# Cross-attention scores from one 97-row k stack per pair of heads

## The diff under test

The two stacks become one, for a pair of heads: 32 rows of k_hi, 32 of k_lo, 32 of k_hi and the row of ones, 97 rows. A half of a tile is then four products of 128 columns, each a whole sum by itself, where it was four products of 256 columns. Each product still loads a tile of 128 columns of k as its weights. The stack of a group is filled by 12 transfers from 32 partitions instead of 6 from 64, with as many bytes; q takes 12 transfers instead of 6, with half the bytes.

```diff
-K_MOVES, Q_MOVES = 6 * 16, 6 * 16
+PR, ST = 2 * D, 6 * D
+K_MOVES, Q_MOVES = 12 * 16, 12 * 16
...
-        k_pair = sb("k_pair", [P, KC, 2, SP], F32R)
-        k_one = sb("k_one", [HR + 1, KC, 2, SP], F32R)
-        q_pair = [sb(f"q_pair{n}", [P, KC, 2, HB * TQ], F32R) for n in range(2)]
-        q_max = [sb(f"q_max{n}", [HR + 1, KC, 2, HB * TQ], F32R) for n in range(2)]
+        k_stack = sb("k_stack", [P, PAIRS, SP], F32R)
+        q_stack = [sb(f"q_stack{n}", [ST + 1, PAIRS, P], F32R) for n in range(2)]
...
-                for hf in range(2):
-                    rows = slice(hf * HR, (hf + 1) * HR)
-                    cols = slice(hf * HB * TQ, (hf + 1) * HB * TQ)
-                    move(sp, q_pair[c][0:HR, :, hf], q_hi[rows, :, cols], q_in)
-                    move(sp, q_pair[c][HR:P, :, hf], q_hi[rows, :, cols], q_in)
-                    move(sp, q_max[c][0:HR, :, hf], q_lo[rows], q_in)
+                for j in range(4):
+                    rows, pairs = slice(j * PR, (j + 1) * PR), slice(j, PAIRS, 4)
+                    wide, half = slice(j * P, (j + 1) * P), slice(j % 2 * P, (j % 2 + 1) * P)
+                    move(sp, q_stack[c][0:PR, pairs], q_hi[rows, :, wide], q_in)
+                    move(sp, q_stack[c][PR:2 * PR, pairs], q_hi[rows, :, wide], q_in)
+                    move(sp, q_stack[c][2 * PR:ST, pairs], q_lo[rows, :, half], q_in)
...
-                for hf in range(2):
-                    rows = slice(hf * HR, (hf + 1) * HR)
-                    move(sp, k_pair[0:HR, :, hf, cols], k_hi[gr % 2][rows, :, 0:n], k_in[gr])
-                    move(sp, k_pair[HR:P, :, hf, cols], k_lo[gr % 2][rows, :, 0:n], k_in[gr])
-                    move(sp, k_one[0:HR, :, hf, cols], k_hi[gr % 2][rows, :, 0:n], k_in[gr])
+                for j in range(4):
+                    rows, pairs = slice(j * PR, (j + 1) * PR), slice(j, PAIRS, 4)
+                    move(sp, k_stack[0:PR, pairs, cols], k_hi[gr % 2][rows, :, 0:n], k_in[gr])
+                    move(sp, k_stack[PR:2 * PR, pairs, cols], k_lo[gr % 2][rows, :, 0:n], k_in[gr])
+                    move(sp, k_stack[2 * PR:ST, pairs, cols], k_hi[gr % 2][rows, :, 0:n], k_in[gr])
...
-                for hf in range(2):
-                    o = s_ps[half % 3][0:r, hf * HB * TQ:(hf + 1) * HB * TQ]
-                    mm(o, k_pair[:, m, hf, cols], q_pair[c][:, m, hf], start=True, stop=False)
-                    ins = mm(o, k_one[:, m, hf, cols], q_max[c][:, m, hf], start=False, stop=True)
+                for j in range(4):
+                    q = 4 * m + j
+                    ins = mm(s_ps[half % 3][0:r, j * P:(j + 1) * P], k_stack[0:ST + 1, q, cols], q_stack[c][:, q],
+                             start=True, stop=True)
                 ins.then_inc(scores_ready, 1)
```

More of the change, by code:

```diff
@@ L312, in build @@
         made = [t[:, k] for t in (sv, so) for k in range(KC)]
-        flat_pair = k_pair[:].rearrange("p k h s -> p (k h s)").bitcast(F32)
+        flat_pair = k_stack[:].rearrange("p q s -> p (q s)").bitcast(F32)
         got = [[t[:, q * 4 * C:(q + 1) * 4 * C].rearrange("p (n c) -> p n c", c=C) for q in range(QUADS)]
@@ L435, in stack_q @@
                     sp.wait_ge(scores_ready, (b - 1) * TILES * 2)
-                for hf in range(2):
-                    rows = slice(hf * HR, (hf + 1) * HR)
-                    cols = slice(hf * HB * TQ, (hf + 1) * HB * TQ)
-                    move(sp, q_pair[c][0:HR, :, hf], q_hi[rows, :, cols], q_in)
-                    move(sp, q_pair[c][HR:P, :, hf], q_hi[rows, :, cols], q_in)
-                    move(sp, q_max[c][0:HR, :, hf], q_lo[rows], q_in)
+                for j in range(4):
[4 more added lines that the diff above has]
+                    move(sp, q_stack[c][2 * PR:ST, pairs], q_lo[rows, :, half], q_in)
             def stack_max(sp, b, c):
                 sp.wait_ge(max_rows_made, b + 1)
-                move(sp, q_max[c][HR:HR + 1].rearrange("o m h n -> o (m h n)").rearrange("o (q n) -> o q n", n=P),
-                     max_rows[:], max_in)
+                move(sp, q_stack[c][ST:ST + 1], max_rows[:], max_in)
             def stack_k(sp, b, gr, main):
@@ L655, in begin @@
                 s.activation(v_sb[:], ones[:, 0:1].to_broadcast(v_sb.shape), ACT.Copy).then_inc(ones_set, 1)
-                s.activation(k_one[HR:HR + 1].rearrange("o m h s -> o (m h s)"),
-                             ones[HR:HR + 1, 0:1].to_broadcast([1, KC * 2 * SP]),
-                             ACT.Copy).then_inc(ones_set, 1)
+                s.activation(k_stack[ST:ST + 1].rearrange("o q s -> o (q s)"),
+                             ones[ST:ST + 1, 0:1].to_broadcast([1, PAIRS * SP]), ACT.Copy).then_inc(ones_set, 1)
             def load_res(act, p):
```

## What the kernel has to compute

```python
# x = x + cross_attention(layernorm(x), ctx, ctx)
h, d = 16, 16
scale = d ** (-0.5)
qh = (q @ Wq.T + bq).reshape(b, t, h, d).transpose(0, 2, 1, 3)     # b=32, t=64
kh = (k @ Wk.T + bk).reshape(b, -1, h, d).transpose(0, 2, 1, 3)    # 1601 rows of context
vh = (v @ Wv.T + bv).reshape(b, -1, h, d).transpose(0, 2, 1, 3)
attn = jnp.einsum('bhtd,bhsd->bhts', qh, kh) * scale
attn = jax.nn.softmax(attn, axis=-1)
out = jnp.einsum('bhts,bhsd->bhtd', attn, vh)
# then self-attention (causal) and a mixture of 8 experts with top 2, both on the 64 tokens
```

## The kernel as it stood

| what | value |
|---|---|
| median of 3 runs | 1932.23 us (1929.27 to 1932.42) |
| the profiled execution, its time | 1928.05 us |
| its span in the trace | 1926.3 us |
| granted TensorE clock, share of full speed | 0.966 |
| TensorE matmul busy | 1773.2 us (92%), 24240 instructions |
| TensorE weight load busy | 1611.1 us (84%) |
| VectorE busy | 1096.9 us (57%) |
| ScalarE busy | 860.3 us (45%) |
| GpSimd busy | 693.3 us (36%) |
| SyncE queue (q1) | 192576 packets, 263.76 MB, 56.0% of 16 engines |
| first product of each score pair (k_pair) | x1664, busy 451.2 us, mean 296 ns |
| second product (k_one) | x1664, busy 431.1 us, mean 284 ns |

### Profiler output for the unedited kernel

The page is one execution under the profiler, slowest core; times in us unless marked ns, Lnnn a source line. Parts: engine busy times, 40 slices in busy tenths (PEclk is TensorE's granted clock), DMA queues, the critical chain, the costliest instruction groups (busy, mean ns, idle before and its releaser), DMA issues.

```text
span 1926.3 us, 57202 instructions
## 1 busy us (share of the span) xinstructions
PE 1773.2 (92%) x24240; PEld 1611.1 (84%) x24240; DVE 1096.9 (57%) x2412; ACT 860.3 (45%) x1615; POOL 693.3 (36%) x683
## 2 busy tenths in 40 slices
PE   6779999999999999999999999999999999997391
PEld 5768898989899898989999998989899998986171
DVE  4434565656557566656666575666565665653313
ACT  3334454445454455445445554554455454543020
POOL 4223334343434334342434334343434343321121
PEclk9989999999999999999999999999999999998596
DMA  6897566656556565656656464666666665641244
GB/s 151 221 315 178 124 161 146 154 142 151 145 133 160 122 163 146 154 146 155 160 135 169 121 166 118 160 160 148 149 151 151 147 155 122 161 115 47 68 127 159
DMA packets 205182, 286.89 MB, mean 149 GB/s; under 512 B 21632, under 2 KB 194048, under 8 KB 204416
## 3 DMA queue, kind: packets, MB, share of 16 engines
q1 hardware_dynamic: 192576, 263.76, 56.0%
q0 software_dynamic: 3520, 11.08, 1.7%
q10 hardware_dynamic: 8832, 8.39, 1.4%
HBM read 75.19 MB, written 25.28 MB: 52 GB/s over the span
## 4 chain that ended last, share of the span: by engine, by line
PE 83%; DMA 4%; issue 4%; DVE 4%; POOL 2%; SPq 1%; ACT 1%; DVEq 0%; POOLq 0%; ACTq 0%
PE yz_ps L1057 28%; PE s_ps L1106 10%; PE yz_ps L1089 10%; PE s_ps L1107 10%; PE o_ps L1122 9%; PE x_ps L1063 6%; PE yz_ps L1063 2%; PE x_ps L1186 2%; PE x_ps L1204 2%; DMA ctx_raw<-in_ctx_t 1%; DVE k_lo L820 1%; SPq L429 1%; PE x_ps L1161 1%; DMA results<-so,goes_to 1%; DMA k_one<-k_hi 1%
## 5 line engine op out<-in xcount | busy, mean ns | idle before, releaser
L827 DVE TENSOR_REDUCE maxima<-yz_ps 128x1 f32<-128x384 f32 (+1 forms) x1024 | 557.1, 570 | 287.5 <-PE yz_ps L1089 271.8
L673 ACT ACTIVATE probs<-s_ps 128x512 f32<-128x512 f32 (+1 forms) x832 | 479.2, 597 | 220.7 <-PE s_ps L1107 204.4
L1106 PE MATMUL s_ps<-q_pair,k_pair 128*128 128x256 f32 (+1 forms) x1664 | 451.2, 296 | 10.0 <-issue 10.0
L1107 PE MATMUL s_ps<-q_max,k_one 65*128 65x256 f32 (+1 forms) x1664 | 431.1, 284 | 0.0
L564 POOL CAST ctx_hi<-ctx_raw 128x768 fp32r<-128x768 f32 (+1 forms) x128 | 108.9, 851 | 724.9 <-DMA ctx_raw<-in_ctx_t 468.3
L1089 PE MATMUL yz_ps<-k_hi,q_hi 128*128 128x384 f32 (+1 forms) x1024 | 336.2, 363 | 21.3 <-issue 9.1
L1106 PEld LDWEIGHTS s_ps<-q_pair,k_pair 128*128 128x128 f32 (+1 forms) x1664 | 311.3, 187 | 36.3 <-issue 31.2
L1107 PEld LDWEIGHTS s_ps<-q_max,k_one 65*128 65x128 f32 (+1 forms) x1664 | 311.2, 187 | 6.8 <-issue 3.6
L685 ACT ACTIVATE k_hi<-yz_ps,bk 128x384 fp32r<-128x384 f32 (+1 forms) x256 | 152.3, 595 | 289.9 <-PE yz_ps L1057 271.4
L820 DVE SCALAR_TENSOR_TENSOR k_lo<-yz_ps,bk,k_hi 128x384 fp32r<-128x384 f32 (+1 forms) x256 | 162.6, 635 | 199.3 <-ACT k_hi L685 193.5
L566 POOL TENSOR_TENSOR ctx_lo<-ctx_raw,ctx_hi 128x768 fp32r<-128x768 f32 (+1 forms) x128 | 245.4, 1917 | 10.3
(11 more groups left out here) (160 smaller groups left out, 2149.7 us busy)
## 6 DMA issues: line engine op xcount, KB each, us to landing
ctx_raw<-in_ctx_t SPq DMA_DIRECT2D x96, 384.0 KB, 4.7
k_pair<-k_hi SPq DMA_DIRECT2D x192, 192.0 KB, 3.6
k_pair<-k_lo SPq DMA_DIRECT2D x192, 192.0 KB, 4.0
k_one<-k_hi SPq DMA_DIRECT2D x192, 192.0 KB, 4.3
q_pair<-q_hi SPq DMA_DIRECT2D x128, 128.0 KB, 3.1
ctx_raw<-in_ctx_t SPq DMA_DIRECT2D x32, 449.0 KB, 5.5
k_pair<-k_hi SPq DMA_DIRECT2D x64, 224.5 KB, 4.9
k_pair<-k_lo SPq DMA_DIRECT2D x64, 224.5 KB, 5.1
```

Of the source, the lines that this page charges most:

```text
L673: s.activation(probs[n % PROBS][0:r, m * 512:(m + 1) * 512], s_ps[(2 * n + m) % 3][0:r, :], ACT.Exp).then_inc(probs_ready, 1)
L827: v.tensor_reduce(maxima[:, gr, j:j + 1], yz(b - 1, a_(gr, j))[:, 0:real_cols(gr)], AX.X, ALU.max).then_inc(a_reduced, 1)
L1106: mm(o, k_pair[:, m, hf, cols], q_pair[c][:, m, hf], start=True, stop=False)
L1107: ins = mm(o, k_one[:, m, hf, cols], q_max[c][:, m, hf], start=False, stop=True)
```

## Expected

TensorE was taken to bound the kernel; 3,328 score products × 0.015 = 50 us saved, less a few us for waits and 2 to 5 us for transfers, gave 1888 us, with a range of 1872 to 1936 us.

## On the chip

The edit cost 10.4% of the run time.

The kernel after took 2132.05 us (2126.19 to 2138.98, 4 runs) against 1931.32 us of the kernel before. The ratio is 1.1042 with an interval of 1.1004 to 1.108: about 201 us slower, where 1888 us was forecast.

The account below looks back on a forecast made before the run.

Parts of the forecast that it names:

- That TensorE bounds the kernel: Whole kernel: TensorE's work is 83% of the chain of waits, the two score products 10% each, about 385 us.
- The transfers were charged 2 to 5 us: Transfers filling the stack: 12 smaller ones per group carry as many bytes, wanted only a batch later; cost 2 to 5 us.
- No gain of half the columns: Score products: the 128-column weight load sets a floor, so the distance falls from 0.12 to about 0.105 us, not 0.06.
- the new distance: Score products in TensorE's stream: starts would be about 0.105 us apart after the change, against 0.12 us before.
- an average over eight products (with wq): Products with wq, 64 moving columns: eight take 1.0 us, one 0.268 us, so 0.105 us apart, taken to confirm the floor.
- the sum: TensorE's stream: 3,328 score products, each 0.015 us closer to the next, save 50 us.
- A few us for waits that come to light: Behind TensorE's shorter stream: newly exposed waits take a few us off the 50 us gain.
- VectorE and ScalarE did not take over: Other engines: VectorE at 57% and ScalarE at 45% would not become the bottleneck.
- The way to the other side that was named: Score products: fp32r at 128 columns costs both plain passes, 0.236 us, adding 386 us, about 2318 us; slower overall: 0.28.

## Review

### Why the prediction was wrong

The main cause of the slower kernel is the number of transfers that SyncE's queue must hand out. Each holds the queue for about 0.60 us, be it 96 KB or 192 KB, and the change makes 30 more per batch: 6 more in each of four groups of k and 6 more for q. With the new products kept and the transfers put back to 6 for a group and 6 for q (same bytes) the ratio to the kernel before went from 1.104 to 1.014, which is about 173 of 201 us. With the old products and 12 transfers it was 1.077.

- **That TensorE bounds the kernel** was right before and wrong after: its share of the chain of waits fell from 83% to 50%, and SyncE's queue took 25%.
- **The transfers were charged 2 to 5 us. This is the step that failed.** The charge rested on bytes, which for k don't change, on the 4% of DMA in the chain, and on when the *scores* want the stack. It did not price the queue: 30 more transfers at 0.64 us would be 19 us per batch, and the trace has 17 us (the queue held for 1310 instead of 769 us in all), where a batch took 53 us (in the kernel before GpSimd's scatters, one pair of them for two batches, were 106.1 us apart). What the 30 transfers cost was about 173 us, or 5 to 6 us per batch; the rest seems to have fitted into time in which the queue had stood idle. Nor did it ask who else waits for the stack. ScalarE may write k_hi of a group only when the transfers of the group two before have left the buffer, and the load of the next context stands behind them in the same queue. Half of these 173 us came with q's transfers, which stand right ahead of those of k's first group: with them alone put back from 12 to 6 the ratio went from 1.104 to 1.060.
- **No gain of half the columns, since each product still loads 128 columns of weights**, was right: with 128 moving columns the score products are 0.112 us apart, and 0.06 us where the weights have 65 columns. The size of the term was off. It took the new distance to be 0.105 us, an average over eight products (with wq) whose second follows the first sooner: the loads of that run start 0.11 us apart as well. The full tiles thus gain 0.008 us per product (3,072 of them, about 25 us), the 256 products of the last tiles, which the sum did not treat apart, 0.06 us each (about 15 us). These 40 us are an estimate, where the sum had 3,328 × 0.015 = 50 us. With narrow and wide products side by side, both with 6 transfers and with GpSimd's scatters two slots earlier, matmul busy time fell by 36 us and the time by 23 us.
- **A few us for waits that come to light** was too small. Even with the transfers put back the kernel was 29 us slower than the one before. TensorE reached the first maxima product of a batch before GpSimd had made q_hi: 34.2 us of idle instead of 9.1 us. After one such wait of 2.25 us TensorE ran at the lower of its two levels (1.2 GHz, granted clock 0.50) for about 6 us, and in the middle of the run, 500 to 1300 us, the granted clock was 0.97 and 0.96 instead of 0.99 and 1.00. Sending GpSimd's scatters two slots earlier took 65 us off the narrow products and 13 us off the wide ones. VectorE and ScalarE did not take over, as foreseen; the engine that was not looked at did.
- **The way to the other side that was named**, two passes of the plain type for fp32r at 128 columns (0.236 us each), did not happen. The slower side came from the queue.

The Trainium skill bears on this in "DMA: Bandwidth & Descriptors", section "Rules for kernel authors": issuing from several engines gives no more bandwidth, it only saves the time that a sequencer needs to issue. Here just that time was the bottleneck; that another engine's queue would relieve it wasn't tried. The same section advises to coalesce small transfers and says that under 64 KB most of the time is overhead. In these traces the queue's share of the cost hardly depends on size: about 0.60 us at 32 KB and at 96 KB, 0.62 to 0.71 us (median) at 192 KB.

What stays open: with 12 transfers for a group of k and 12 for q the narrow products are dearer than the wide ones (2132 against 2070 us, ratios 1.104 and 1.077), though they make the shorter stream. TensorE stood longer before the maxima products, 79.7 us until k_lo was made and 68.0 us in waits of the kind that q_hi ended with 6 transfers, against 49.7 and 40.2 us, and its clock was lower, 0.910 against 0.945. The same number of transfers also held the queue a little longer, 1310 against 1276 us; those of the change read 32 partitions each, the others 64. Which of these is cause and which effect was not taken apart.

### What to carry to other kernels

Price a transfer twice, by its bytes and by its time in the queue that issues it, here 0.64 us and more; multiply by the transfers per period, and look for everything that waits behind them in that queue and for the buffers they read, not only for the data they bring. Where the load of the weights sets the pace, as it did here with 128 moving columns and 128 of weights, read the saving from the starts of the loads or from a whole period of the stream: an average over a short run holds its shorter first step. A stream that gets shorter meets waits that it used to hide, and the clock can fall behind them, as it did here after 2.25 us of idle: look at which engine will be next to be late.

### What the runs showed of the hardware

- A plain transfer within SBUF held SyncE's queue for 0.60 us in the median at 96 KB and at 32 KB (k and q after) and for 0.62 to 0.71 us at 192 KB (k before), with 0.04 us to the next. Single ones took up to 2.2 us in the kernel before and 2.9 us in the one after.
- fp32r products of 128 moving columns are 0.112 us apart with 128 columns of weights and 0.06 us with 65. With 256 moving columns they are 0.12 us apart with either. So at 256 columns the product sets the pace, at 128 the load of the weights, and no further penalty for a short product was seen.
- In a run of such products that are bound by their loads the second follows the first after 0.06 us and the others after 0.112 us; the product ahead of the run seems dearer by the same 0.05 us (0.26 instead of 0.21 us for a maxima product of 450 columns).
- After 2.25 us of idle the granted clock was 0.50 for about 6 us, though TensorE was busy all the time.
